# Gate product of a mixture layer with one 16-column stationary operand

## The diff under test

The upper and the lower part of the gate weights lie side by side in one tensor, eight and eight columns for each chunk. A matmul with the upper part of the tokens gives upper by upper in rows 0 to 7 and lower by upper in rows 8 to 15; one with the lower part of the tokens gives the remaining terms (lower by lower among them, which the kernel before left out). Sixteen rows are copied and turned, and VectorE adds the two halves ahead of the maxima.

```diff
-        gate_s = split_pair("gate", [P, (KC - 1) * NE + P])
+        gate_s = sb("gate_parts", [P, (KC - 1) * 2 * NE + P], F32R)
+        gate_parts = gate_s[:, 0:KC * 2 * NE].rearrange("p (c h n) -> p c h n", c=KC, h=2)
...
+        both_parts = sb("both_parts", [P, HT, NE])
...
-        logits = q_rt[0][0:NE, :]
+        logits = q_rt[0][0:2 * NE, :]
...
-            for part in gate_s:
-                pool.memset(part[:].bitcast(F32), 0.0).then_inc(gate_step, 1)
+            pool.memset(gate_s[:].bitcast(F32), 0.0).then_inc(gate_step, 2)
...
-                act.activation(logits, tr[0][0:NE, :], ACT.Copy).then_inc(t_free[0], 1)
+                act.activation(logits, tr[0][0:2 * NE, :], ACT.Copy).then_inc(t_free[0], 1)
...
-            act.activation(gate_s[0][:, 0:KC * NE], gate_raw[:].rearrange("p c n -> p (c n)"), ACT.Copy
-                           ).then_inc(gate_step, 1)
+            act.activation(gate_parts[:, :, 0, :], gate_raw[:], ACT.Copy).then_inc(gate_step, 1)
...
                 dve.wait_ge(*tr_full(("gate_t", 2, s, 0)))
+                parts = tr[1][:, 0:HT * 2 * NE].rearrange("p (t h n) -> p t h n", t=HT, h=2)
+                chain_r.step(dve.tensor_copy(top[:], parts[:, :, 0, :]))
+                chain_r.wait()
+                dve.tensor_tensor(both_parts[:], parts[:, :, 1, :], top[:], ALU.add).then_inc(t_free[1], 1)
+                dve.wait_ge(*tr_free(("gate_t", 2, s, 0)))
                 for t in range(HT):
-                    last = dve.max(top[:, t, :], tr[1][:, t * NE:(t + 1) * NE])
-                    if t < HT - 1:
-                        chain_r.step(last)
-                last.then_inc(t_free[1], 1)
-                dve.wait_ge(*tr_free(("gate_t", 2, s, 0)))
+                    chain_r.step(dve.max(top[:, t, :], both_parts[:, t, :]))
...
-            dve.tensor_tensor(gate_s[1][:, 0:KC * NE], gate_raw[:].rearrange("p c n -> p (c n)"),
-                              gate_s[0][:, 0:KC * NE].bitcast(F32), ALU.subtract).then_inc(gate_step, 1)
+            dve.tensor_tensor(gate_parts[:, :, 1, :], gate_raw[:], gate_parts[:, :, 0, :].bitcast(F32), ALU.subtract
+                              ).then_inc(gate_step, 1)
...
                 for c in cs:
-                    at = slice(NE * c, NE * c + P)
-                    last = product(pe, tr[0][:], [part[:, at] for part in gate_s], [part[:, c, :] for part in xt_s],
-                                   c == 0, c == KC - 1)
+                    both = gate_s[:, 2 * NE * c:2 * NE * c + P]
+                    pe.matmul(tr[0][:], both, xt_s[0][:, c, :], start=c == 0, stop=False)
+                    last = pe.matmul(tr[0][:], both, xt_s[1][:, c, :], start=False, stop=c == KC - 1)
...
-                    last = pe.transpose(tr[1][:, t * NE:(t + 1) * NE], logits[:, t * P:(t + 1) * P],
-                                        ident[0:NE, 0:NE])
+                    last = pe.transpose(tr[1][:, t * 2 * NE:(t + 1) * 2 * NE], logits[:, t * P:(t + 1) * P],
+                                        ident[0:2 * NE, 0:2 * NE])
```

## What the kernel has to compute

```python
def moe(x, gate_w, up_w, down_w):
    b, s, d = x.shape
    xf = x.reshape(b * s, d)
    gp = jax.nn.softmax(xf @ gate_w.T, axis=-1)
    ew, _ = jax.lax.top_k(gp, K)
    ew = ew / (jnp.sum(ew, axis=-1, keepdims=True) + 1e-09)
    ef = jax.nn.silu(xf @ up_w.T) @ down_w.T
    out = ef * jnp.sum(ew, axis=-1, keepdims=True)
    return out.reshape(b, s, d)
```

## Baseline

| | before |
|---|---|
| median of 3 runs | 820.05 us (819.82 to 821.56) |
| the profiled execution | 820.65 us, its span 818.8 us |
| mean granted TensorE clock | 0.998 |
| PE busy | 802.6 us, 98% of the span |
| DVE, ACT, POOL busy | 420.9, 319.2, 361.4 us (51, 39, 44%) |

### Its profile

The page is one execution under the profiler, slowest core; times in us unless marked ns, Lnnn a source line. Parts: engine busy times, 40 slices in busy tenths (PEclk is TensorE's granted clock), DMA queues, the critical chain, the costliest instruction groups (busy, mean ns, idle before and its releaser), DMA issues.

```text
span 818.8 us, 18453 instructions
## 1 busy us (share of the span) xinstructions
PE 802.6 (98%) x7414; PEld 639.7 (78%) x7414; DVE 420.9 (51%) x922; ACT 319.2 (39%) x678; POOL 361.4 (44%) x268
## 2 busy tenths in 40 slices
PE   6999999999999999999999999999999999999998
PEld 5877777777777777777788778878886888888886
DVE  6633344443444433445846487467687684445151
ACT  4133333333333333343336335264263433426140
POOL 2514444444444443435555354534455574335320
PEclk9999999999999999999999999999999999999999
DMA  8103111111111111113311010201102232243301
GB/s 310 62 12 97 40 46 48 48 48 48 48 48 48 48 48 48 48 61 102 103 53 47 15 44 2 91 25 41 52 2 78 78 102 78 78 154 103 104 1 51
DMA packets 22205, 52.42 MB, mean 64 GB/s; under 512 B 3088, under 2 KB 9360, under 8 KB 22032
## 3 DMA queue, kind: packets, MB, share of 16 engines
q1 hardware_dynamic: 22160, 51.79, 19.3%
HBM read 49.61 MB, written 2.16 MB: 63 GB/s over the span
## 4 chain that ended last, share of the span: by engine, by line
PE 93%; POOL 2%; DVE 2%; DMA 1%; SPq 1%; issue 1%; ACT 0%; POOLq 0%; ACTq 0%
PE proj L133 23%; PE proj L135 21%; PE proj L134 21%; PE quad L133 5%; PE quad L135 5%; PE quad L134 5%; PE quad L1506 2%; PE quad L1453 2%; PE quad L1570 2%; PE quad L1580 2%; PE tr L1489 2%; PE quad L1489 2%; PE tr L1534 1%; DMA mask_raw<-in_mask 1%; POOL unit_hi L477 0%
## 5 line engine op out<-in xcount | busy, mean ns | idle before, releaser
L505 POOL TENSOR_TENSOR unit_lo<-raw,unit_hi 128x1024 fp32r<-128x1024 f32 x50 | 124.1, 2492 | 112.8 <-ACT unit_hi L730 112.1
L133 PE MATMUL proj<-unit_hi 128*128 128x512 f32 x378 | 154.7, 409 | 8.3 <-DVE unit_lo L1266 6.3
L135 PE MATMUL proj<-unit_hi,unit_lo 128*128 128x512 f32 x378 | 148.4, 393 | 0.0
L134 PE MATMUL proj<-unit_lo,unit_hi 128*128 128x512 f32 x378 | 148.0, 392 | 0.0
L133 PE MATMUL proj<-xt_s_hi,unit_hi 128*128 128x512 f32 x256 | 101.2, 395 | 0.0
L134 PE MATMUL proj<-xt_s_lo,unit_hi 128*128 128x512 f32 x256 | 99.8, 390 | 0.0
L135 PE MATMUL proj<-xt_s_hi,unit_lo 128*128 128x512 f32 x256 | 99.6, 389 | 0.0
L133 PEld LDWEIGHTS proj<-unit_hi 128*128 128x128 f32 x378 | 71.3, 189 | 34.3 <-issue 20.7
L135 PEld LDWEIGHTS proj<-unit_hi,unit_lo 128*128 128x128 f32 x378 | 71.2, 188 | 15.8
L134 PEld LDWEIGHTS proj<-unit_lo,unit_hi 128*128 128x128 f32 x378 | 71.4, 189 | 13.1
L692 ACT ACTIVATE probs<-probs,exp_bias 128x257 f32<-128x257 f32 x128 | 63.5, 500 | 30.5 <-DVE exp_bias L1001 30.5
(11 more groups left out here) (203 smaller groups left out, 1478.9 us busy)
## 6 DMA issues: line engine op xcount, KB each, us to landing
raw<-in_units SPq DMA_DIRECT2D x50, 512.0 KB, 3.7
res<-in_ctx_main SPq DMA_DIRECT2D x15, 768.0 KB, 4.4
x_raw<-in_x SPq DMA_DIRECT2D x8, 256.0 KB, 7.7
v_last_now<-vlast_scratch SPq DMA_DIRECT2D x64, 32.0 KB, 1.7
res<-in_x SPq DMA_DIRECT2D x2, 1024.0 KB, 6.1
out<-res SPq DMA_DIRECT2D x8, 256.0 KB, 3.2
mask_raw<-in_mask SPq DMA_DIRECT2D x16, 64.2 KB, 4.0
raw<-in_wq SPq DMA_DIRECT2D x1, 1024.0 KB, 8.6
```

The source lines that it names most:

```text
L133: pe.matmul(out, left[0], right[0], start=first, stop=False)
L134: pe.matmul(out, left[0], right[1], start=False, stop=False)
L135: return pe.matmul(out, left[1], right[0], start=False, stop=last)
L505: pool.tensor_tensor(lo[:, at, :], unit_raw[v], hi[:, at, :].bitcast(F32), ALU.subtract).then_inc(unit_ready, 1)
```

## Forecast, written ahead of the run

The prediction took TensorE, busy 98% of the span, to bound the kernel. 820.05 us less 1.86 us for eight product steps gave 818.2 us, with nothing counted for the saved memset; range 817.2 to 819.6 us.

## Measured

The kernel now needs 0.68% more time.

| | before | after |
|---|---|---|
| median | 819.93 us (819.76 to 821.56, 6 runs) | 826.39 us (825.16 to 826.71, 6 runs) |
| ratio | 1 | 1.0068, 95% interval 1.0056 to 1.0080 |
| span of the profiled execution | 818.8 us | 824.6 us |

The account below looks back on a forecast made before the run.

Parts of the forecast that it names:

- Eight steps of 0.233 us are saved, 1.86 us.: In the two gates: four of twelve product steps removed from each, at about 0.23 us a step; saves 1.86 us.
- Stationary operands still fill 128 columns and the transposes stay four per gate, so nothing comes back on TensorE.: On TensorE in both gates: claimed that the change adds no time there to set against the removed steps.
- The products behind the gate don't wait.: Behind the first gate: pt_diag ready at 624.11, gate issues to about 624.6; bank slack shrinks from 1.0 to 0.5 us.
- VectorE's part of the gate: On VectorE in the gate: one copy and one addition more, 0.17 and 0.19 us, with gaps about 0.45 us.
- The strongest way to the other side, a late pt_diag and a halved clock, 821.5 us.: At the first gate: pt_diag or bank late, TensorE idles, clock halves, dozen steps cost 2.4 us; 821.5 us; slower 0.06.

## Afterwards

### Why the prediction was wrong

The prediction gave 818.2 us (817.2 to 819.6), with a chance of 0.06 for slower. Measured were 826.39 us, ratio 1.0068 (1.0056 to 1.0080).

**The main cause.** The change makes the gate tensors smaller and adds a small one, and so moves xt_s (tokens) and h_s (hidden values of the feed-forward part) down by 384 bytes per partition, while the weight buffers that they are multiplied with stay. Their start addresses, equal modulo 256 before, then differ by 128, and each step over 512 columns that reads them starts 233 ns after the last instead of 227. With 384 unused bytes put in, so that the same new instructions ran at the old addresses, the kernel took 818.5 us. With the old instructions at the new addresses it took 828.65 us. That is 7.9 and 8.7 us for addresses alone (7.3 and 8.2 by the profiled spans). That the two operands' distance decides, and neither the address itself nor anything else in the layout, was seen tensor by tensor: with xt_s alone off by 128 the steps over xt_s were 233 ns apart and those over h_s 227, and with both operands at 256 modulo 512 all were 227.

**Eight steps of 0.233 us are saved, 1.86 us.** Right. At the old addresses each gate became 0.94 us shorter, 1.88 us in both, and 818.5 us was measured where the sum said 818.2. The step of 0.233 us was read at full clock: granted were 1.00 from 622.6 to 625.6 us. The medians of that series show 1.5 us (820.0 and 818.5), as 0.3 us was lost ahead of the gates.

**"Stationary operands still fill 128 columns and the transposes stay four per gate, so nothing comes back on TensorE."** This step failed. It looked at the instructions that the diff edits and took the pace of all others as given. The 768 unchanged steps of the feed-forward part took 4.7 us more (6.2 ns each), those in the two attention layers 2.2 us, and a wait that came with them cost TensorE another 1.6. The signs were in the diff: a tensor's size is changed, and another is declared ahead of the operands of most products.

**The products behind the gate don't wait.** Right in both places. The product behind the first gate reads pt_diag, which GpSimd fills, and a later one needs a bank that VectorE frees behind its part of the gate. At the old addresses pt_diag was ready at 624.43 us, and TensorE started the gate's last step only at 624.66, so that the next product could issue 0.23 us later: the gate ended last by 0.46 us where 0.4 was forecast. VectorE's part of the gate grew by 0.43 us, from 0.73 to 1.16 (forecast: 0.45); the bank was free at 637.55 and taken at 638.16, a slack of 0.6 us where 0.5 was forecast.

**The strongest way to the other side, a late pt_diag and a halved clock, 821.5 us.** It did not happen. The kernel became slower by a way that the prediction did not have among its rivals, so the chance of 0.06 for slower had nothing of the kind in it. The clock of one half ahead of the gate (0.53 granted, steps of 0.43 us) proved harmless as well: in the run with the old addresses TensorE took those steps at full pace and then sat idle for 1.51 us until VectorE had written xt_s_lo.

**A second loss came with the first.** By 548 us the slower steps had moved VectorE against GpSimd by 0.12 us. A subtraction of VectorE with two operands in SBUF, 0.69 us before, now started 0.10 us behind GpSimd's subtraction of 2.40 us and took 2.84 us. TensorE, which needed what VectorE made next, stood idle for 1.55 us. It was so in all four kernels with xt_s at a distance of 64 or 128, where VectorE started 0.04 to 0.12 us behind GpSimd, and in none of the four with 0 or 256, where it started up to 0.02 us ahead. That the order decides and not the address is seen in the kernel before itself: at 395.51 us an instruction of VectorE with two operands in SBUF, 0.37 us as a rule, started 0.11 us behind GpSimd's subtraction and took 2.56 us. That the slower steps alone shifted the order is argued from the 0.12 us; no run moved the one without the other. The Trainium skill, "GPSIMD Engine Reference", section "Specifications", says that GpSimd's SBUF interfaces are shared with VectorE and that there is contention with VectorE instructions that have two SBUF inputs. By that rule one of the two must be held back, and the trace agrees: before, when VectorE was first by 0.02 us, GpSimd's instruction took 2.94 us and VectorE's 0.69.

**What stays open.** Why equal addresses modulo 256 are faster was not tried: which reads meet, and whether moving one operand by some other distance would be free. Between distances of 64 and 128 the price is the same for h_s and 2 ns less for xt_s; no other distance of these tensors was run. The cross attention, too, shifted by some tenths with every layout (-0.8 to +0.8 us at 403 us), and that was not traced to its tensors.

### What to carry to other kernels

When a change alters the size or the order of SBUF tensors, print the start addresses of both operands of the costly products, before and after, and try a distance of 0 or 256 bytes modulo 512, the two that ran at full pace here; an unused tensor of some hundred bytes does it. Before a slowdown is laid on the new instructions, compare the pace of instructions that did not change: if that has moved, run the old program in the new layout and the new one in the old. In a kernel that TensorE fills to 98%, 6 ns per step outweigh a gate made one third shorter.

### What the runs showed of the hardware

- Within a long run of such steps, a step with a 128x128 stationary operand and 512 moving float32 columns started every 226 to 227 ns when the two operands' start addresses were equal modulo 256 (distances 0 and 256), and every 233 ns, mostly as 229 and 237 to 238 in turn, at a distance of 128. At 64 it was 231 to 233 ns on the mean. The granted clock was 1.00 in all these stretches. The Trainium skill, "TensorE: Matmul & The Clock Gate", section "Back-to-back issue gap", gives about 216 ns for a single isolated gap at 512 columns; no stretch of this kernel's steps, each with its own weight load, came below 226, and the figure to use for them is the measured 226.7.
- The first five or so steps behind a matmul of another kind are slower also where the addresses are equal modulo 256. In the kernel before, five steps over h_s behind transposes take 709.51 - 708.36 = 1.15 us, 230 ns each; from 709.51 us on they are 226 to 227 ns apart. So the 233 ns of the gate's own steps, which the saving of 1.86 us was worked out from, can't be laid on the gate tensors' addresses.

```profile
708.36 0.39 PE L134 MATMUL quad<-unit_lo,h_s_hi 128*128 128x512 f32 x1
...
709.51 0.39 PE L133 MATMUL quad<-unit_hi,h_s_hi 128*128 128x512 f32 x1
```

- Of two instructions of VectorE and GpSimd that read SBUF at once, each with two operands there, the one that came first, if only by 0.02 to 0.12 us, kept its pace and the other paid: VectorE 0.69 or 2.84 us, GpSimd 2.94 or 2.40 us.
